# One more fp32 product on TensorE between the turned first rows and the first query projection

## The diff under test

`warm_up(1)` is called once more, between `turn_rows("rows1", 0)` and `whole_query(0)`. It makes one plain fp32 product of x with itself (128x128 by 128x256) into the bank `s_ps[0]`, which is read by nobody before it is written anew. The rest of the list is only wrapped differently.

```diff
-                warm_up(3), turn_rows("rows1", 0), whole_query(0), whole_query(1), query(2), query(3), query(4), query(5), query(6), fold_delta()
-                query(7), gates_and_deltas(), key(0), gather(), ...
+                warm_up(3), turn_rows("rows1", 0), warm_up(1), whole_query(0), whole_query(1), query(2), query(3), query(4), query(5), query(6)
+                fold_delta(), query(7), gates_and_deltas(), key(0), gather(), ...
```

More of the change, by code:

```diff
@@ L1182, in _ @@
                 pe.wait_ge(sem["ident_loaded"], 16)
-                warm_up(3), turn_rows("rows1", 0), whole_query(0), whole_query(1), query(2), query(3), query(4), query(5), query(6), fold_delta()
-                query(7), gates_and_deltas(), key(0), gather(), key(1), value(0), spread_masks(0), scores(0), value(1), scores(1), spread_masks(1)
-                item(0), fold(0), scores(2), item(1), turn(0), fold(1), scores(3), scores(4), fold(2), values(0), turn(1), scores(5), fold(3)
-                output(0), values(1), turn_item(0), turn(2), item(2), fold(4), output(1), turn(3), fold(5), values(2), scores(6), fold(6), output(2)
@@ L1187, in _ @@
[L1187 to L1194, removed]
@@ L1195, in _ @@
-                turn_rows("rows3", 1), logits(1), ups(0), gates(0), gates(1), turn_weights(1), ups(1), share(0), gates(2), ups(2)
+                warm_up(3), turn_rows("rows1", 0), warm_up(1), whole_query(0), whole_query(1), query(2), query(3), query(4), query(5), query(6)
+                fold_delta(), query(7), gates_and_deltas(), key(0), gather(), key(1), value(0), spread_masks(0), scores(0), value(1), scores(1)
+                spread_masks(1), item(0), fold(0), scores(2), item(1), turn(0), fold(1), scores(3), scores(4), fold(2), values(0), turn(1), scores(5)
@@ new lines, in _ @@
+                fold(3), output(0), values(1), turn_item(0), turn(2), item(2), fold(4), output(1), turn(3), fold(5), values(2), scores(6), fold(6)
+                output(2), values(3), turn(4), scores(7), turn_item(1), output(3), item(3), turn_item(2), values(4), turn(5), fold(7), item(4)
+                values(5), turn(6), turn_rows("rows2", 0), output(4), turn_item(3), item(5), output(5), values(6), turn(7), item(6), turn_item(4)
+                output(6), turn_item(5), values(7), item(7), scores(8), output(7), turn_item(6), item(8), turn_item(7), scores(9)
@@ new lines, in _ @@
+                turn_rows("rows2", 1), item(9), scores(10), turn_item(8), item(10), turn(8), scores(11), item(11), turn_item(9), turn(9), values(8)
+                item(12), turn_item(10), output(8), values(9), turn_item(11), item(13), scores(12), turn(10), item(14), turn_item(12), output(9)
+                item(15), turn(11), turn_item(13), values(10), scores(13), turn_item(14), turn(12), values(11), scores(14), output(10), output(11)
+                turn_item(15), turn(13), values(12), scores(15), turn(14), residual(), values(13), output(12), turn_rows("rows3", 0), values(14)
@@ L1197, in _ @@
+                turn(15), turn(16), output(13), logits(0), values(15), values(16), output(14), output(15), output(16), turn_weights(0)
+                keep_clock(10, s_ps[1]), turn_rows("rows3", 1), logits(1), ups(0), gates(0), gates(1), turn_weights(1), ups(1), share(0), gates(2)
+                ups(2)
                 for i in range(LAG, DUOS + 1):
```

## The computation

```python
x = x + _L0_attn_ref(_layernorm(x, axis=-1), L0_attn_Wq, L0_attn_Wk, ...)
# in _L0_attn_ref
q_flat = hidden_states @ Wq       # (tokens, 256) @ (256, 2048)
k_flat = hidden_states @ Wk
v_flat = hidden_states @ Wv
```

## Where the time went without the edit

| | before |
|---|---|
| median of 3 timed runs | 228.66 us (227.62 to 229.35) |
| the profiled execution's own time | 214.47 us |
| its span, slowest core (core 4) | 212.3 us |
| spans of cores 0 to 7 | 210.1, 210.4, 212.0, 210.0, 212.3, 210.4, 209.7, 211.8 us |
| mean granted TensorE clock per core | 0.998 to 1.000 |
| TensorE busy | 200.3 us (94%) |
| VectorE, ScalarE, GpSimd busy | 149.4, 134.4, 108.9 us |
| chain that ended last, by engine | TensorE 82%, VectorE 8%, DMA 4%, ScalarE 2% |

### One profiled run, no edit

One profiled execution on the slowest core, in us unless ns is written; L12 is line 12 of the kernel. 1 busy time (PEld: TensorE's weight loads), 2 busy tenths in 40 slices (PEclk: granted clock), 3 DMA queues, 4 the chain that ended last, 5 costly groups with the idle time before them and its releaser, 6 DMA issues.

```text
span 212.3 us, 4116 instructions; the slowest of 8 cores (209.7 to 212.3 us)
## 1 busy us (share of the span) xinstructions
PE 200.3 (94%) x1475; PEld 185.1 (87%) x1475; DVE 149.4 (70%) x293; ACT 134.4 (63%) x312; POOL 108.9 (51%) x99
## 2 busy tenths in 40 slices
PE   0899999989999899999999998999999999999995
PEld 0689978878998788888899998999999999999993
DVE  0423679999998784888878777757778675566653
ACT  2346658888879747689998744575545546665420
POOL 1155323486166197464767444658545645567400
PEclk9999999999999999999999999999999999999999
DMA  5999894854320000640004099615644531000001
GB/s 153 270 323 308 250 246 144 249 174 148 82 69 0 3 0 0 134 179 0 3 0 151 19 308 313 245 25 200 232 151 148 173 127 51 3 0 0 5 0 49
DMA packets 7492, 26.20 MB, mean 123 GB/s; under 512 B 1072, under 2 KB 1968, under 8 KB 7472
## 3 DMA queue, kind: packets, MB, share of 16 engines
q1 hardware_dynamic: 7184, 25.83, 38.9%
q10 hardware_dynamic: 288, 0.11, 0.2%
HBM read 25.67 MB, written 0.26 MB: 122 GB/s over the span
## 4 chain that ended last, share of the span: by engine, by line
PE 82%; DVE 8%; DMA 4%; ACT 2%; issue 1%; POOL 1%; ACTq 0%; DVEq 0%
PE bank L111 20%; PE bank L113 19%; PE bank L112 19%; PE bank L997 6%; PE bank L1081 3%; PE bank L1011 3%; PE bank L916 3%; PE bank L970 3%; DMA s_stage<-fold 2%; DMA s_X<-x 2%; PE bank L1141 2%; DVE s_woL L650 2%; PE bank L1175 1%; DVE s_sums L709 1%; PE bank L978 1%
## 5 line engine op out<-in xcount | busy, mean ns | idle before, releaser
L424 POOL TENSOR_TENSOR s_probs<-s_probs,s_rinv 128x512 f32<-128x512 f32 (+1 forms) x17 | 16.8, 990 | 23.3 <-DVE s_rinv L683 23.3
L765 DVE TENSOR_TENSOR s_act<-bank,s_silu 128x512 f32<-128x512 f32 x16 | 11.0, 687 | 15.5 <-PE bank L113 15.5
L430 POOL TENSOR_TENSOR s_item_rstd<-s_item_var,s_neghalf 128x4 f32<-128x4 f32 x16 | 16.1, 1009 | 11.0 <-DVE s_item_var L711 10.6
L111 PE MATMUL bank<-s_wdnH,s_innerL 128*128 128x256 f32 x64 | 18.2, 284 | 0.0
L585 ACT ACTIVATE s_innerH<-bank 128x512 fp32r<-128x512 f32 x16 | 9.5, 595 | 13.6 <-DVE bank L775 13.6
L112 PE MATMUL bank<-s_wdnL,s_innerH 128*128 128x256 f32 x64 | 18.1, 283 | 0.0
L113 PE MATMUL bank<-s_wdnH,s_innerH 128*128 128x256 f32 x64 | 18.1, 283 | 0.0
L578 ACT ACTIVATE s_silu<-bank 128x512 f32<-128x512 f32 x16 | 9.5, 596 | 12.7 <-PE bank L113 12.6
L758 DVE TENSOR_TENSOR s_wdnL<-s_raw,s_wdnH 128x512 fp32r<-128x512 f32 x16 | 15.5, 967 | 2.5 <-ACT s_wdnH L561 2.4
L440 POOL TENSOR_TENSOR s_wgu3L<-s_raw,s_wgu3H 128x512 fp32r<-128x512 f32 x8 | 11.2, 1424 | 8.6 <-ACT s_wgu3H L554 8.6
L440 POOL TENSOR_TENSOR s_wgu0L<-s_raw,s_wgu0H 128x512 fp32r<-128x512 f32 x8 | 11.1, 1414 | 7.5 <-ACT s_wgu0H L554 7.5
(11 more groups left out here) (241 smaller groups left out, 783.4 us busy)
## 6 DMA issues: line engine op xcount, KB each, us to landing
s_raw<-experts SPq DMA_DIRECT2D x16, 768.0 KB, 5.8
s_stage<-attn SPq DMA_DIRECT2D x17, 512.0 KB, 7.7
s_stage<-fold SPq DMA_DIRECT2D x8, 384.0 KB, 3.4
s_X<-x SPq DMA_DIRECT2D x1, 256.0 KB, 4.0
s_stage<-ctx SPq DMA_DIRECT2D x1, 256.0 KB, 3.3
s_raw<-shared SPq DMA_DIRECT2D x1, 256.0 KB, 2.6
out<-s_X SPq DMA_DIRECT2D x2, 128.0 KB, 1.8
s_router<-router SPq DMA_DIRECT2D x1, 66.0 KB, 3.5
```

Of the source, the lines that this page charges most:

```text
L111: nc.tensor.matmul(out, ll, rh, start=start, stop=False, skip_group_check=True)
L424: nc.gpsimd.tensor_tensor(probs, probs, unit_slot("rinv", u)[:, heads_of(i)].unsqueeze(2).to_broadcast(list(probs.shape)), ALU.mult).then_ ...
L430: nc.gpsimd.tensor_tensor(item_slot("item_rstd", r), item_slot("item_var", r), s["neghalf"][:], ALU.pow).then_inc(sem["item_rstd_ready"], 1)
L765: nc.vector.tensor_tensor(s["act"][:, d % ACT_RING, :], up_ps[d % 2][:], s["silu"][:, d % PAIRED, :], ALU.mult).then_inc(sem["act_ready"], 1)
```

## Forecast, written ahead of the run

The prediction took TensorE to bound the kernel (busy 94% of the span). From 228.66 us it subtracted 1.7 us, the low end of 1.7 to 2.1 us given back, for about 227.0 us, range 225.0 to 229.2 us.

## Measured

Run time went down by 0.83%.

| | before | after |
|---|---|---|
| median of 6 runs each | 228.14 us | 213.0 us |
| lowest run | 214.33 us | 212.71 us |
| ratio, after to before | | 0.9917 (95% interval 0.9893 to 0.9941) |
| the profiled execution's own time | 214.47 us | 212.71 us |
| its span, slowest core | 212.3 us | 210.5 us |

The medians can't be set against each other: four of the six runs of before, the three known at the prediction among them, and one of after took over 227 us; where the records show it, cores of one die ran at a lower granted clock (0.86); the ratio is taken without those runs, from two of before and five of after. The change made the kernel 0.83% faster, 0.0083 x 214.5 = 1.8 us (1.3 to 2.3 us by the interval).

A forecast was written before the change was run, and what follows sets the result against it.

The forecast's parts named there:

- The late cores lose 2.2 us at the start and carry them to the end: First two query projections: cores 2, 4 and 7 lose 2.2 us, which reach the end nearly whole.
- Filling the gap gives back 1.7 to 2.1 us: TensorE's idle 0.78 us near 8.6 us: filling it raises the slow cores' clock sooner, returning 1.7 to 2.1 us.
- The product delays the first projection by 0.1 to 0.2 us: Ahead of the first query projection: a product of 0.86 to 0.97 us in 0.78 us delays 0.2 us at most.
- The time, 227.0 us: Whole kernel: 1.7 us saved, taken from 228.66 us, gives about 227.0 us.
- The other side: another core loses its early rise: First projection: cores 2, 4, 7 stay late; product delays 0.2 us or costs another core its rise; 228.9 to 231 us.

## Looking back

### Why the prediction was right in its mechanism and wrong in its level

**Main cause.** TensorE sat idle for 0.78 us between the turned first rows and the first two query projections, and on some cores its clock then rose from the lower level (1.2 GHz) to the higher (2.4 GHz) only in the middle of these projections. With one product in that gap their sixteen passes took 4.45 us instead of 5.90 us on core 4, the slowest core before, and the slowest span fell from 212.3 to 210.5 us, the ratio of the times to 0.9917. Call a core late when its sixteen passes took over 5.2 us. Over all traces of both kernels and their variants, 0 of 40 cores were late with the gap filled wholly or half, and 16 of 40 with 0.78 us or more of idle time ahead of the projections. The idle time is the cause and not the work: the fourth product ahead of the turn left 2 of 8 cores late, and so did the product in the gap with 1.14 us of idle time behind it, while two products of the identity in the gap left none. The Trainium skill, page "TensorE: Matmul & The Clock Gate", Part 1, says that "the default state is throttled, and activity releases the throttle"; the traces agree, with a median pass of 634 ns on the late core and 379 ns once the gap was filled.

**Step by step.**

- *The late cores lose 2.2 us at the start and carry them to the end.* Right: the distance was 2.2 to 2.3 us at 32, at 81 and at 210 us.
- *Filling the gap gives back 1.7 to 2.1 us.* The timed gain, where the granted clock stayed at 1.00, was 1.8 us (1.3 to 2.3 us), but the trace shows that this is in part luck. The gain was forecast as nearly the whole 2.2 us between a late and an early core. On core 4 the passes gave back only 5.90 - 4.45 = 1.45 us, as its clock still rose after the projection had begun; another 0.47 us of its 2.0 us shorter span came from x, which was there at 4.42 us instead of 4.89 us; the change doesn't touch its load.
- *The product delays the first projection by 0.1 to 0.2 us.* Too much: the projection started 4.53 us after x both times. The price of a product was taken against the idle time alone. But the idle time as printed runs from the modelled end of the turning products, and the next product starts before that end. In the changed kernel the extra one started at 7.96 us and the projection at 8.95 us, 0.99 us of room for an estimated 0.86 to 0.97 us (with the fourth product put ahead of the turn, four products took 3.75 us at the lower level where three take 2.90 us, 0.85 us more), and ScalarE's copy ended at 8.21 + 0.60 = 8.81 us, 0.14 us ahead of the projection as before (9.42 - 9.28 us): the copy still sets the start.
- *The time, 227.0 us.* This step failed. The saving was subtracted from a median of 228.66 us, which came from three runs of 227.6 to 229.4 us. Two later runs of the kernel before took 214.33 and 214.65 us, and five of six of the changed one 212.71 to 213.25 us, a median of 213.0 us over all six. The profiled run's own 214.47 us stood beside the median and was left as "a difference that no row explains"; it was the better base, and 214.47 - 1.7 = 212.8 us would have been 0.2 us from the median measured.
- *The other side: another core loses its early rise.* None lost it by the 2 us of a late core, but four lost a part: cores 0, 3, 5 and 6 took 3.69 us for the sixteen passes before and 3.78 to 4.42 us after, and core 6, the shortest before, became one of the two that set the time. Whether the product does this or the chance of the single execution is not shown: over all traces 24 of 40 cores took 3.70 us or less with the gap and 17 of 40 with it filled. Another loss was missed altogether, and a second set of runs showed it.

**Where the gain is not kept.** With the same two kernels in later runs, on a chip whose granted clock fell to 0.81 behind the start, the ratio was 0.999 (0.9968 to 1.0012), though five of eight cores of the kernel before were late and none of the changed one. Filled with identity products instead, wholly or half, the gap gave 0.9969 (0.9944 to 0.9995) and 0.9981 (0.9954 to 1.0009). Of the lead of some 2 us, 1.0 us is paid back near 23 to 27 us, where half of the changed kernel's cores had a granted clock near 0.50, the lower level, and none of the late cores of before; where the rest went is not shown. Over the eight traces of those runs, 4 or 5 of 8 cores had that stretch in each of the four with the gap filled (19 of 32), and 0 to 2 of 8 in each of the four with an idle gap (5 of 32). So filling the gap makes the second fall more frequent. It goes mostly with a clock that rose only while the first projections ran: of 16 cores with the gap filled whose passes took more than 3.70 us, 15 had that stretch, and of the 16 at 3.69 or 3.70 us four; of the 13 late cores none. How the filled gap leads to the fall is open. In the changed kernel, four identity products laid among the sixteen thin passes (four columns each) that run just ahead of it left it on five of eight cores. The 0.81 itself is the clock that the Trainium skill, page "TensorE: Matmul & The Clock Gate", Part 1, gives as "13/16" for a die with at least three cores at dense matmuls. The rows agree with it in the level alone: in the first comparison eight busy cores stayed at 1.00, and in the later runs the 0.81 ended after 7 to 15 us with TensorE still busy.

### What to carry to other kernels

Look at the time that the same early instructions take on every core, not only on the slowest: when it falls into two groups with the same waits and the granted clock reads 1.00, an idle moment of under 1 us ahead of it can be the reason, and a product that nobody reads, laid into that moment, need not delay what follows (here the projection started 4.53 us after x with it and without). A gain at the start that is bought with the clock has to be measured under every condition of the clock; here it was 0.8% at 1.00 and 0.1 to 0.3% at 0.81, mostly within the noise. Before the trace of a single execution is taken for the gain, subtract what came from elsewhere, as here the earlier arrival of x. And before a saving is subtracted from a median, compare the median with the profiled run's own time.

### What the runs showed of the hardware that was unexpected

- 0.78 us of idle time were enough to hold back the clock on 3 and 5 of 8 cores; with 0.35 us left it was none of 8. With that gap the sixteen passes took either 3.69 us or at least 5.27 us on every core, and without it 3.69 to 4.45 us.
- The granted clock in the profile doesn't show the rise of the clock at the start: it reads 1.00 while passes take 634 ns that later take 379 ns. Only the durations show it.
- The granted clock fell in the later runs to 0.81 for about 7 to 15 us, beginning 14 to 22 us into the span and on some cores again from 40 to 44 us on, and on some to about 0.50 for some 3 us between 22 and 29 us, with TensorE busy throughout. Where the second fall was priced it cost 1.0 us. It was there on 19 of 32 cores with the gap filled and on 5 of 32 without.
